# A hybrid block on one core: where a turn of the first layer puts its output products and head sums, and who negates the mean of a norm

### What is the reference?

```python
x = x + attn_a(layernorm(x))   # first layer: 32 heads of 64 channels, state 128, conv of 4 taps
x = x + ffn(layernorm(x))      # 16 routed experts (2 per token) and 2 shared ones
x = x + attn_b(layernorm(x))   # second layer: 64 heads of 8 channels
x = x + ffn(layernorm(x))

def attn_a(x):                 # shortened
    proj = x @ Win.T           # x_ssm, z, B, C, dt
    dt = softplus(dt_raw + dt_bias)
    xc, Bc, Cc = (silu(causal_conv(u, w)) for u, w in ...)
    # h_t = exp(dt A) h_{t-1} + (dt xc) B^T;   y_t = h_t C
    y = y * rsqrt(mean(y * y, -1) + 1e-6)
    return (y * silu(z)).reshape(B, T, H * P) @ Wout.T
```

### Which lines change?

In the first layer the second half of an output product moves from the start of an even turn to its middle (`out_middle`), behind the states. The projection `ahead(4)` and the first half of the product (odd turns) move in front of `inside(j, 0)`, so that the insides and acrosses of both heads follow each other. VectorE's order follows that. In even turns ScalarE's `gated_hi` goes behind the third silu, and GpSimd's `gated_lo` goes from in front of the exponents and the normalization to behind the fifth weight split. In all four norms ScalarE negates the mean, which GpSimd did, and the third norm takes the statistics in the order of the others.

```diff
 def out_early(j):
-    if j == PAIRS - 1:
-        return [("A", 0), ("A", 1)]
-    return [("O", j // 2 - 2, 1, dh) for dh in range(2)] if j >= 4 and j % 2 == 0 else []
+    return [("A", 0), ("A", 1)] if j == PAIRS - 1 else []
+
+def out_middle(j):
+    return [("O", (j - 4) // 2, 1, dh) for dh in range(2)] if j >= 4 and j % 2 == 0 else []
...
# TensorE, first_layer (the orders of filling and emptying banks change alike)
                     states(j, 1)
                     ahead(3)
+                    project_out(out_middle(j))
                     mix(j, 1, 0)
                     mix(j, 1, 1)
+                    ahead(4)
+                    project_out(out_late(j))
                     inside(j, 0)
                     across(j, 0)
-                    ahead(4)
-                    project_out(out_late(j))
                     inside(j, 1)
                     across(j, 1)
                     ahead(5)
...
# ScalarE, norm_v and first_layer
+                cs = slice(2 * q, 2 * q + 2)
+                on.wait_ge(sem["ln_mean"], NC * k + 2 * q + 2)
+                act.activation(nbias[:, cs], bn2[:, cs, 0], ACT.Copy, scale=-1.0).then_inc(sem["ln_neg"], 1)
                 on.wait_ge(sem["ln_bias"], NC // 2 * k + q + 1)
...
-                    if j >= 2:
+                    if j >= 3 and j % 2 == 1:
                         gated_hi(j - 2)
...
                     silu_to(2)
+                    if j >= 2 and j % 2 == 0:
+                        gated_hi(j - 2)
                     project_to(4)
...
# VectorE, first_layer and the third norm
-                    taps(2, 1, 2)
+                    taps(2, 1, 2, 3)
                     carry(j, range(NC - 1))
-                    taps(2, 3)
+                    add_out(out_middle(j))
                     mask(j, 1, 0)
...
                     taps(3, 2)
+                    taps(4, 1)
+                    add_out(out_late(j))
+                    taps(4, 2)
                     across(j, 0)
                     inside(j, 0)
...
-                    taps(4, 1)
-                    add_out(out_late(j))
-                    taps(4, 2, 3)
                     across(j, 1)
                     inside(j, 1)
...
+                    taps(4, 3)
                     if j:
                         gate(j - 1)
...
-            layer_norm_paced(2, experts_done)
+            layer_norm(2, experts_done)
...
# GpSimd, deviation and first_layer
                 pool.tensor_scalar(eps_rstd[:, cs], bn2[:, cs, 1], 1e-5, None, ALU.add).then_inc(sem["ln_eps"], 1)
-                pool.tensor_scalar(nbias[:, cs], bn2[:, cs, 0], -1.0, None, ALU.mult).then_inc(sem["ln_eps"], 1)
-                on.wait_ge(sem["ln_eps"], NC * k + 2 * q + 2)
+                on.wait_ge(sem["ln_eps"], NC // 2 * k + q + 1)
                 pool.tensor_tensor(rstd[:, cs], eps_rstd[:, cs], neghalf[:, 0:2], ALU.pow).then_inc(sem["ln_rstd"], 1)
                 on.wait_ge(sem["ln_rstd"], NC // 2 * k + q + 1)
+                on.wait_ge(sem["ln_neg"], NC // 2 * k + q + 1)
                 pool.tensor_tensor(nbias[:, cs], nbias[:, cs], rstd[:, cs], ALU.mult).then_inc(sem["ln_bias"], 1)
...
-                    if j >= 2 and j % 2 == 0:
-                        gated_lo(j - 2)
                     if nxt < PAIRS:
                         exponents(2 * nxt)
                         exponents(2 * nxt + 1)
...
                     project_to(4)
+                    if j >= 2 and j % 2 == 0:
+                        gated_lo(j - 2)
                     project_to(5)
```

More of the change, by code:

```diff
@@ L164, in filled_in_a @@
         order += out_early(j) + [("M", j, 0, 0), ("M", j, 0, 1), ("S", j, 0), ("S", j, 1)]
-        order += [("M", j, 1, 0), ("M", j, 1, 1), ("I", j, 0), ("J", j, 0)] + out_late(j)
-        order += [("I", j, 1), ("J", j, 1)] + ([("F", j - 1, 0), ("F", j - 1, 1)] if j else [])
+        order += out_middle(j) + [("M", j, 1, 0), ("M", j, 1, 1)] + out_late(j)
+        order += [("I", j, 0), ("J", j, 0), ("I", j, 1), ("J", j, 1)] + ([("F", j - 1, 0), ("F", j - 1, 1)] if j else [])
     last = PAIRS - 1
@@ L174, in emptied_by_dve_in_a @@
         order += [("X", j, 0), ("X", j, 1)] + out_early(j) + [("M", j, 0, 0), ("M", j, 0, 1), ("S", j, 0), ("S", j, 1)]
-        order += [("M", j, 1, 0), ("M", j, 1, 1), ("J", j, 0), ("I", j, 0)] + out_late(j)
-        order += [("J", j, 1), ("I", j, 1)] + ([("F", j - 1, 0), ("F", j - 1, 1)] if j else [])
+        order += out_middle(j) + [("M", j, 1, 0), ("M", j, 1, 1)] + out_late(j)
+        order += [("J", j, 0), ("I", j, 0), ("J", j, 1), ("I", j, 1)] + ([("F", j - 1, 0), ("F", j - 1, 1)] if j else [])
     last = PAIRS - 1
@@ L363 @@
  wb0 cb nw dskip ci_st ci0 ci1 ci2 mv0 mv1 mv2
- const zero ln_stat ln_mean ln_eps ln_rstd ln_v ln_hi unit proj dve_done act_done hi split narrow
+ const zero ln_stat ln_mean ln_eps ln_neg ln_rstd ln_v ln_hi unit proj dve_done act_done hi split narrow
  tap0 tap term light silu z decay decay_act expo expo_sel expd ud state square sq_sum nrm normed decay_pool nar_zero ln_bias
@@ L1840, in layer_norm @@
                     low(k, q)
[L1842 to L1851, removed]
             def add_out(units):
```

### What did one profiled run look like?

The page is one execution under the profiler, slowest core; times in us unless marked ns, Lnnn a source line. Parts: engine busy times, 40 slices in busy tenths (PEclk is TensorE's granted clock), DMA queues, the critical chain, the costliest instruction groups (busy, mean ns, idle before and its releaser), DMA issues.

```text
span 961.5 us, 23119 instructions
## 1 busy us (share of the span) xinstructions
PE 884.6 (92%) x9370; PEld 739.3 (77%) x9370; DVE 715.7 (74%) x1261; ACT 585.5 (61%) x914; POOL 590.9 (61%) x603
## 2 busy tenths in 40 slices
PE   8799999999999999999999999899789898899992
PEld 6588888888878888788888787799566446777892
DVE  4778889789788888887897866663584987357654
ACT  4788778777687787687777524243488346142341
POOL 3795697679678686876886763524337851232432
PEclk9899999999999999999999999999899999999997
DMA  3231211112111212121110193783103112451745
GB/s 124 66 119 67 78 45 67 55 54 80 53 59 56 78 45 77 45 67 56 45 57 2 37 279 121 240 302 123 61 4 104 27 24 59 134 162 61 255 177 170
DMA packets 68416, 89.78 MB, mean 93 GB/s; under 512 B 11570, under 2 KB 49494, under 8 KB 68310
## 3 DMA queue, kind: packets, MB, share of 16 engines
q1 hardware_dynamic: 63062, 77.81, 25.2%
q0 software_dynamic: 3072, 8.39, 2.8%
q10 hardware_dynamic: 2176, 2.10, 0.7%
HBM read 59.57 MB, written 8.52 MB: 71 GB/s over the span
## 4 chain that ended last, share of the span: by engine, by line
PE 62%; DVE 21%; POOL 7%; ACT 5%; issue 4%; DMA 2%; SPq 0%; ACTq 0%; DVEq 0%; POOLq 0%
PE psum L824 23%; DVE arena L1960 7%; PE psum L1132 6%; PE psum L796 5%; PE psum L903 4%; PE psum L895 4%; PE psum L948 3%; PE psum L1146 3%; DVE arena L1997 2%; PE psum L1271 2%; PE psum L1051 1%; DVE v L2389 1%; PE psum L1305 1%; PE psum L1235 1%; DVE arena L2016 1%
## 5 line engine op out<-in xcount | busy, mean ns | idle before, releaser
L824 PE MATMUL psum<-vT,split 128*128 128x512 f32 x1368 | 344.8, 402 | 8.0 <-DVE arena L1960 5.6
L1960 DVE SCALAR_TENSOR_TENSOR arena<-psum,arena 128x1023 f32<-128x1023 f32 (+2 forms) x208 | 265.7, 1277 | 74.5 <-ACT arena L1464 51.9
L824 PEld LDWEIGHTS psum<-vT,split 128*128 128x128 f32 x1368 | 250.5, 189 | 63.5 <-DVE arena L1960 7.1
L1464 ACT ACTIVATE arena<-psum,arena 128x512 f32<-128x512 f32 x160 | 109.3, 691 | 69.2 <-PE psum L824 68.1
L1481 ACT ACTIVATE arena<-arena 128x1024 f32<-128x1024 f32 x80 | 84.4, 1058 | 33.3 <-POOL arena L2568 22.0
L2568 POOL TENSOR_TENSOR arena<-arena,v 128x1021 f32<-128x1021 f32 x32 | 76.3, 2386 | 43.9 <-DVE arena L1960 43.8
L2541 POOL TENSOR_TENSOR split<-arena,split 128x256 fp32r<-128x256 f32 x114 | 83.5, 741 | 31.6 <-ACT split L1389 31.6
L796 PE MATMUL psum<-ident,arena 128*128 128x128 f32 x568 | 72.9, 274 | 9.6 <-POOL arena L2598 6.1
L796 PEld LDWEIGHTS psum<-ident,arena 128*128 128x128 f32 x568 | 64.0, 140 | 20.8 <-POOL arena L2598 9.7
L1132 PE MATMUL psum<-arena,vT 128*128 x496 | 68.9, 283 | 4.3 <-issue 2.5
L1132 PEld LDWEIGHTS psum<-arena,vT 128*128 128x128 f32 x496 | 62.0, 196 | 7.4 <-issue 6.9
(11 more groups left out here) (287 smaller groups left out, 1723.0 us busy)
## 6 DMA issues: line engine op xcount, KB each, us to landing
bcast<-scratch_a SPq DMA_DIRECT2D x32, 512.0 KB, 3.6
vT<-arena SPq DMA_DIRECT2D x62, 256.0 KB, 3.3
arena<-in_w_a SPq DMA_DIRECT2D x16, 768.0 KB, 4.2
arena<-in_wout_a SPq DMA_DIRECT2D x8, 256.0 KB, 2.6
scratch_v<-v SPq DMA_DIRECT2D x8, 256.0 KB, 5.3
arena<-scratch_y ACTq DMA_DIRECT2D x8, 256.0 KB, 5.1
arena<-scratch_y SPq DMA_DIRECT2D x8, 256.0 KB, 4.9
arena<-in_wg SPq DMA_DIRECT2D x4, 512.0 KB, 5.6
```

The costliest lines, as they stand in the source:

```text
L824: m = pe.matmul(bank, split[:, t % SPLITS, i, q, :], vT[:, j, q, half * BANK:(half + 1) * BANK], start=(n == 0), stop=(n == 3 * KD - 1))
L1464: act.activation(tile[:, hs], wide_of(t)[:, hs], ACT.Identity, scale=w[:, TAPS - 1:TAPS], bias=0.0).then_inc(sem["tap0"], 1)
L1960: dve.scalar_tensor_tensor(out=tile[:, s:T], in0=bank[:, 0:T - s], scalar=cw_a[:, j, i, TAPS - 1 - s:TAPS - s], in1=tile[:, s:T], op0=ALU. ...
```

### How long did it take before?

| what | value |
|---|---|
| time, median of 3 runs | 973.88 us (970.33 to 974.84) |
| the profiled execution: time, span | 962.74 us, 961.5 us |
| TensorE busy | 884.6 us (92%) |
| VectorE, ScalarE, GpSimd busy | 715.7, 585.5, 590.9 us |
| share of the chain that ended last | PE 62%, DVE 21%, POOL 7%, ACT 5%, issue 4%, DMA 2% |

### Faster or slower?

The edit cost 1.4% of the run time.

The changed kernel takes 985.14 us (median of 10 runs, 979.59 to 991.27) against 974.36 us of the kernel before (median of 10 runs beside them): the ratio is 1.0137, interval 1.0099 to 1.0174. By this ratio it is slower by about 1.4%; the two medians lie 10.8 us apart. The prediction had 971.5 us, with 964.5 to 977.5 as its range.

A forecast was written before the change was run, and what follows sets the result against it. The prediction took TensorE to set the first layer's pace. Waits removed (-7.7 us), time coming back (+6.5) and the norms (-1) gave about -2 us: 971.5 us, range 964.5 to 977.5.

The forecast's parts named there:

- Both old waits go: TensorE's first-layer waits at even turns' ends, 5.2 us for GpSimd's normalization and 2.5 for VectorE's sum, vanish: at most 7.7 us.
- Something comes back through the late gate: In even turns gate waits for the later gated_lo: 0.7 to 1.4 us lost in each of seven pairs, about 5 to 10.
- The way to the other side: The late gate stalls TensorE by 2 us per pair, 14 against 8.7 gained: 979 us; slower had a chance of 0.15.
- The norms: All four norms lose one small GpSimd operation per quarter, 0.26 us: some 1 us saved; the third may give some back.

### Why was the prediction wrong: gate's one buffer cost more than the waits that went?

**The main cause.** `gate` is the VectorE operation that multiplies the normalized heads with silu(z) and writes the gated result; `gated_lo` is the GpSimd operation that reads this result to make the low part of the next product's operand. The result has one buffer, so `gate` may not overwrite it before `gated_lo` has read it. In even turns the change puts `gated_lo` behind GpSimd's exponents, normalization, last sum of a convolution (`light`) and two weight splits. `gate` therefore waits seven times, 32.2 us in all, and TensorE seven times for the PSUM bank that `gate` empties, 15.2 us in all; behind six of the seven waits TensorE's granted clock is then at half for a while. With this move alone, in the kernel before, the time rose to 987.48 us, 1.5% above (interval 0.8 to 2.3%). With the whole change but a second buffer for the gated result, which takes away just this wait, it fell to 961.00 us, 1.1% below (0.4 to 1.8%). The changed kernel stands at 1.4% above (1.0 to 1.7%).

**Both old waits go: right.** The prediction said that TensorE's waits at the end of even turns, 5.2 us for the normalization and 2.5 us for VectorE's sum of inside and across, would vanish. In the changed kernel one wait of 1.2 us is left there between 110 and 560 us.

**Something comes back through the late gate: right in its mechanism, too small in its size.** This is the step that failed: the prediction put 6.5 us into its sum for what comes back, and between the changed kernel and the one with the second buffer the first layer differs by 26.5 us. Two things are in that difference, the waits and the clock behind them.

**The waits: 15.2 us where the sum had 6.5.** The prediction had 0.7 to 1.4 us lost per pair of turns, from a gate 2.6 to 3.3 us later and 1.9 us of slack with TensorE 1.1 us earlier. Counted from the start of the transposes F (they bring the normalized heads back for `gate`), that is a gate 3.7 to 4.4 us later against 3.0 us of slack. The runs showed 4.5 us against 2.75 us. Before, F started here, and `gate` emptied the bank of the first F 1.93 us later (272.44 plus half of 1.28, less 271.15):

```profile
271.15 1.09 PE L796 MATMUL psum<-ident,arena 128*128 128x128 f32 x8 [0.70 <-POOL arena L2598]
```

In the changed kernel `gate` empties that bank after 6.43 us (279.10 plus half of 1.29, less 273.31), and TensorE is ready to use it after 4.68 us (277.99 less 273.31). That makes 1.75 us, and the trace shows a wait of 1.95 us. Over the seven places the mean is 2.2 us and the longest 3.3 us. The prediction read the slack off the scaled values that one of the next turn's transpose units needs; the first thing that stops TensorE is the PSUM bank of the first F, which the next turn's first T unit, two units earlier, takes over.

**The clock: missing from the prediction.** Behind the wait of 1.95 us the granted clock was 0.50 from 280.10 to 283.40 us. From the first T unit to the fourth, with a projection between, the changed kernel took 5.74 us there (279.94 to 285.68 us); with the second buffer the same stretch took 4.04 us (302.17 plus a quarter of 1.91, to 306.69 us). That is 1.7 us, nearly as much as the wait itself. In five of the seven places the stretch took 5.74 to 5.96 us, 8.8 us too much together. In one, behind a wait of 1.96 us, the clock stayed at 1.00 and the stretch took 4.42 us, 0.4 us too much. In the last the clock was 0.50 for 5.5 us, which by an estimate cost half of that, 2.75 us. Waits and slow stretches together, 15.2 and about 12 us, make some 27 us, against the 26.5 us by which the two first layers differ.

**The way to the other side was named, but priced too low.** A stall of 2 us per pair was to give 979 us, and slower had a chance of 0.15. The stall came (2.2 us), the slow clock came on top of it, and the time is 985.14 us.

**The grouping of the insides and acrosses: left out of the sum, a small gain.** From the mix to the last projection of an even turn, the same pieces of work in another order (first the kernel before, then the one with the second buffer):

```profile
325.35 1.95 PE L895 MATMUL psum<-arena 128*128 128x128 f32 x16
...
333.97 3.02 PE L824 MATMUL psum<-vT,split 128*128 128x512 f32 x12
```

```profile
319.13 1.99 PE L898 MATMUL psum<-arena 128*128 128x128 f32 x16
...
327.44 3.02 PE L827 MATMUL psum<-vT,split 128*128 128x512 f32 x12
```

8.62 us before, 8.31 us with the insides and acrosses in one run. Such 0.3 us in 14 turns are about 4 us (an estimate), and with the waits that went (7.7 us, less the 2.9 us that are left there) they account for most of the 11.0 us that the first layer gains once the buffer is there. The grouping alone was not run, so its gain is not shown by itself.

**The norms: about even, not 1 us faster.** The prediction counted 0.26 us per norm, some 1 us in all, for the negation of the mean that leaves GpSimd. But the product behind it still needs the negated mean, and in these rows ScalarE makes it for one quarter only behind its copy of the quarter before. ScalarE in the second norm, the changed kernel and then the kernel with only the gated parts moved, whose norms are those of before:

```profile
586.31 0.59 ACT L1386 CAST vT<-psum 128x512 fp32r<-128x512 f32 x1 [0.53 <-PE psum L819]
586.79 0.21 ACT L1405 ACTIVATE nbias<-bn 128x2 f32<-128x2 f32 x1
587.37 1.09 ACT L1408 ACTIVATE v<-x,nbias,rstd 128x256 f32<-128x256 f32 x2 [0.37 <-POOL nbias L2532]
```

```profile
586.86 0.59 ACT L1382 CAST vT<-psum 128x512 fp32r<-128x512 f32 x1 [0.53 <-PE psum L816]
587.34 1.09 ACT L1401 ACTIVATE v<-x,nbias,rstd 128x256 f32<-128x256 f32 x2
```

A quarter takes 0.58 us longer: 0.21 us for the negation and 0.37 us of waiting for GpSimd's product. The second norm, from TensorE's first filler matmuls to its last narrow product, took 11.9 us before and 13.2 us after, and the fourth 11.8 and 12.4. The first took 16.0 and 15.1 us, and the third, with its statistics in the common order, 29.1 and 27.8. Over the four norms that is 0.4 us less; these are single executions, and none of it can be seen in the medians.

### What carries over to other kernels?

When an operation is moved later on an engine that is not the bottleneck, look for what it reads as well as for what waits for its result: whoever overwrites its input waits too, and with one buffer that is the next producer. Count the slack to the first resource that the bottleneck engine takes over, here a PSUM bank, not to the value that it reads some units later, and ask what the clock does behind a stall: here that cost nearly as much again. The Trainium skill, "Perfetto Trace Analysis", Optimization Strategy, says that the same gap coming back on the engine that should be saturated can mean too few buffers; here it came back seven times, and a second buffer turned 1.4% of loss into 1.1% of gain.

### What did the hardware show unexpectedly?

Waits of TensorE that are alike ended differently. In the changed kernel five waits of 1.95 to 2.11 us were followed by a granted clock of 0.50, the lower level, but one of 1.96 us was followed by 1.00:

```profile
416.75 1.82 PE L799 MATMUL psum<-ident,arena 128*128 128x128 f32 x12 [1.96 <-DVE arena L2041]
```

In the kernel with only the gated parts moved, six waits of 1.52 to 1.54 us at the same places were followed by 1.00, and one of 2.85 us by 0.50. That kernel still has a short wait for the normalization ahead of each. What decides is not settled by these runs. A stall of the bottleneck engine thus cost nearly twice its length in five places, and little more than its length in others.
